# Adjacency build of a two-layer graph network: key patterns in runs of four tiles

### Which function is being tuned?

```python
deg_out = jnp.clip(segment_sum(ones, src, n), 1.0); deg_in = jnp.clip(segment_sum(ones, dst, n), 1.0)
norm = jax.lax.rsqrt(deg_out[src] * deg_in[dst])
msg = (x[src] @ W1 + x[src] * x[dst] @ W2) * norm[:, None]
h = x @ W1 + segment_sum(msg, dst, n)            # twice, with a relu between
...
hw = jnp.einsum('nd,rdf->rnf', features, weight_r)
M = segment_sum(hw[etype, src] / deg[dst][:, None], dst, n)
out = x + where(deg > 0, relu(0.2 * features + 0.8 * M), features)
```

### What was edited?

The buffer of key one-hots is laid out as four runs of four tiles, each run with its 98 keys and the four tiles innermost. A tile's moving operand then steps by 4 elements, 8 bytes. DVE's comparison writes the same 1568 elements in that order, from a new constant `iota_key` that holds every key four times; GpSimd makes it once at the start. The weights' buffer `low` stays as it was.

```diff
     g.iota(m.iota_pair[:, :], pattern=[[z.KEYS, 2], [1, z.NB], [z.NB, z.R]], base=0, channel_multiplier=0, **small)
+    g.iota(m.iota_key[:, :, :], pattern=[[1, z.PCOLS], [0, RUN]], base=0, channel_multiplier=0, **small)
     g.iota(m.iota_low[:, :, :], pattern=[[1, P], [0, TILES]], base=0, channel_multiplier=0, **small).then_inc(made, 1)
...
 TILES = 16
+RUN = 4
...
-        keys = sb("key_hot_buf", [P, 2, z.PCOLS, TILES], BF16)
+        keys = sb("key_hot_buf", [P, 2, TILES // RUN, z.PCOLS, RUN], BF16)
...
-                        v.tensor_tensor(keys[:, n % 2, :, :], m.iota_low[:, 0:z.PCOLS, :],
-                                        bcast(m.build_key[:, at], 1, [P, z.PCOLS, TILES]), ALU.is_equal).then_inc(hots, 1)
+                        shape = [P, TILES // RUN, z.PCOLS, RUN]
+                        v.tensor_tensor(keys[:, n % 2, :, :, :], bcast(m.iota_key[:, :, :], 1, shape),
+                                        bcast(m.build_key[:, at].rearrange("p (c j) -> p c j", j=RUN), 2, shape),
+                                        ALU.is_equal).then_inc(hots, 1)
...
-                            mm = t.matmul(bank[g % 2][:, p // 4, col:col + z.PCOLS], low[:, k, :, j], keys[:, k, :, j],
+                            mm = t.matmul(bank[g % 2][:, p // 4, col:col + z.PCOLS], low[:, k, :, j], keys[:, k, j // RUN, :, j % RUN],
                                           start=True, stop=True)
...
+        m.iota_key = sb("iota_key", [P, z.PCOLS, RUN], BF16)
```

### What does the profiler show before the change?

How to read it: one execution, slowest core, us unless ns; L and a number is a source line. 1 busy time by engine, 2 the same in 40 slices (tenths; PEclk the granted TensorE clock), 3 DMA queues, 4 the chain that set the end, 5 groups by cost and what they waited for, 6 DMA issues and landing times. The chain is left out here.

```text
span 2971.2 us, 60846 instructions
## 1 busy us (share of the span) xinstructions
PE 2791.0 (94%) x22392; PEld 2180.1 (73%) x22392; DVE 1489.3 (50%) x3017; ACT 1423.1 (48%) x2078; POOL 981.9 (33%) x959
## 2 busy tenths in 40 slices
PE   1599999999999989979998989999999999999998
PEld 1476667677777779979985367777777777777777
DVE  6644444444444421140016466666666666666664
ACT  0133333333333320020002378888888888888885
POOL 2000000000000000000000067777777777777771
PEclk9555555555555589969995589999999999999997
DMA  3122222222221279939971622111111111111111
GB/s 98 42 93 92 93 93 92 91 84 90 82 90 76 87 291 363 364 119 359 362 283 58 260 68 50 49 50 49 49 50 49 50 49 50 49 50 49 50 49 36
DMA packets 75745, 334.67 MB, mean 113 GB/s; under 512 B 26422, under 2 KB 28742, under 8 KB 63014
## 3 DMA queue, kind: packets, MB, share of 16 engines
q1 hardware_dynamic: 41610, 268.14, 23.2%
q0 software_dynamic: 31024, 63.60, 8.4%
q10 hardware_dynamic: 3036, 1.93, 0.3%
HBM read 225.22 MB, written 108.38 MB: 112 GB/s over the span
## 5 line engine op out<-in xcount | busy, mean ns | idle before, releaser
L1276 POOL DMA_INDIRECT gathered_rows<-relation_rows,row_index x896 | 925.2, 1033 | 1137.9 <-issue 1137.9
L527 PE MATMUL pair<-key_hot_buf,low_hot_buf 128*128 128x98 bf16 x3136 | 652.2, 367 | 0.9 <-DVE key_hot_buf L481 0.9
L527 PEld LDWEIGHTS pair<-key_hot_buf,low_hot_buf 128*128 128x128 bf16 x3136 | 471.8, 152 | 204.7 <-issue 90.2
L561 ACT CAST a_buf<-pair 128x784 bf16<-128x784 f32 x392 | 318.3, 812 | 608.2 <-PE pair L527 608.2
L479 DVE TENSOR_TENSOR low_hot_buf<-iota_low,pair_low 128x2048 bf16<-128x2048 bf16 x196 | 240.1, 1225 | 524.5 <-PE pair L527 520.7
L1393 PE MATMUL pair_bank<-general_hot_relation,src_index 128*128 128x392 bf16 x1824 | 473.6, 342 | 10.8 <-DVE general_hot_relation L1301 10.1
L824 PE MATMUL sums<-parts,a_in 128*128 128x193 bf16 x4802 | 427.5, 250 | 32.2 <-DMA a_in<-adjacency 31.2
L824 PEld LDWEIGHTS sums<-parts,a_in 128*128 128x128 bf16 x4802 | 419.5, 142 | 40.8 <-DMA a_in<-adjacency 20.6
L1211 ACT CAST pair_fields<-pair_bank 128x784 f16<-128x784 f32 x456 | 337.6, 816 | 146.1 <-PE pair_bank L1393 146.1
L1211 ACT CAST s<-pair_bank 128x784 f16<-128x784 f32 x456 | 337.6, 816 | 75.2 <-PE pair_bank L1393 75.2
L1211 ACT CAST unit_a<-pair_bank 128x784 f16<-128x784 f32 x456 | 332.1, 816 | 0.0
(11 more groups left out here) (202 smaller groups left out, 2878.1 us busy)
## 6 DMA issues: line engine op xcount, KB each, us to landing
a_in<-adjacency SPq DMA_DIRECT2D x98, 1568.0 KB, 8.4
adjacency<-a_buf SPq DMA_DIRECT2D x98, 784.0 KB, 3.3
relation_rows<-tab SPq DMA_DIRECT2D x7, 2048.0 KB, 6.6
gathered_rows<-relation_rows,row_index POOLq DMA_INDIRECT x896
relation_rows<-tab SPq DMA_DIRECT2D x7, 1536.0 KB, 5.3
edge_fields<-edge_field SPq DMA_DIRECT2D x1, 2352.0 KB, 10.9
out<-s SPq DMA_DIRECT2D x1, 1536.0 KB
pair_fields<-edge_fields,pair_row POOLq DMA_INDIRECT x49, 2.7
```

What stands on the lines that cost most here:

```text
L527: mm = t.matmul(bank[g % 2][:, p // 4, col:col + z.PCOLS], low[:, k, :, j], keys[:, k, :, j], start=True, stop=True)
L561: a.copy(a_buf[:, q, :].rearrange("p (c k) -> p c k", c=2), bank[g % 2][:, :, 0:z.KEYS]).then_inc(copied, 1)
L1276: g.indirect_dma_start(rows[:, k, j, :], None, table, bass.IndirectOffsetOnAxis(ap=m.row_index[:, at:at + 1], axis=0)).then_inc(rows_in[k] ...
```

### What were the times without the change?

| | |
|---|---|
| time, median of 3 runs | 2971.91 us (2969.36 to 2975.4) |
| the profiled execution's own time | 2973.22 us |
| its span | 2971.2 us |
| busy PE, DVE, ACT, POOL | 94%, 50%, 48%, 33% |
| the build's pair matmuls start | 111.8 to 1050.0 us |

### What was expected?

TensorE was taken to bound the adjacency build, with DVE's 2.2 us for two groups under its 3 us. Pairs at 107 ns, 79 ns off 3136, save 248 us; predicted 2730 us, range 2560 to 2860.

### Did it help?

Change in run time: -13.9%.

The kernel with the change takes 2558.06 us (median of 4 runs, 2555.3 to 2559.98) against 2971.03 us before: ratio 0.8607, 95% interval 0.8592 to 0.8622, 413 us less. The pair matmuls now start between 110.5 and 632.9 us; they took 938 us before and take 522 us now.

A forecast was written before the change was run, and what follows sets the result against it.

The forecast's parts named there:

- The main cause: In the adjacency build, the moving operand's 32-byte step was held to make a pair take 186 ns instead of 79 ns.
- The step that failed: Granted clock in the adjacency build: columns priced at about 0.80 ns at 0.50; a denser TensorE may get 1.00.
- the likeliest case: Adjacency build: pair paced by its weight load at 107 ns, 79 ns off 3136 pairs, 248 us saved; 2730 us predicted.
- The clock at 1.00: Possibility in the build: a group falls to about 1.2 us, where DVE bounds it, and the whole to about 2570 us.
- The range's lower end: Lower end of the predicted whole-kernel time, 2560 us.
- The term: Pair matmuls of the build: 79 ns off each of 3136 pairs, 248 us, all on TensorE's path.
- The forecast's own estimate for the load: Pair's weight load in the build: 128 columns at 0.80 ns need 103 ns; the recorded 152 ns is a ceiling.
- DVE's comparison of the keys: In the build, DVE's key comparison changes its order, not its size: 1568 elements in 969 ns.
- The rival: In the build, the weight load's step sets the 186 ns; time stays 2972 us, or 2975 with iota; same given 0.08.

### Why was the prediction wrong?

A pair is one load of 128 weight columns and one matmul of 98 columns of the moving operand; a group is eight pairs and two degree matmuls of 392 adjoining columns. The granted clock is a share of 2.4 GHz, and 0.50 is 1.2 GHz.

The main cause is the one that was forecast: TensorE read the moving operand of the pair matmul too slowly, because its elements lay 32 bytes apart. With the step at 8 bytes a pair takes 95 ns in place of 186 at the same granted clock of 0.50, and 3136 pairs give 287 us of the 413. With the 8-byte step put on the weights in place of the moving operand the pair stayed at 180 ns and the kernel at 2954.92 us; with the moving operand's step at 16 bytes, and all else of the change kept, at 181 ns and 2957.92 us.

- **The step that failed is the clock: it was left at 0.50 in the likeliest case (2730 us), and what 1.00 gives stood in that sum as nothing, without a reason.** The clock rose some 6 us into the build, after dense pairs at 95 ns, and was at 0.50 for 61 of its 522 us. Two degree matmuls went from 0.63 to 0.35 us, 99 us in all, and the small matmuls that turn fields gave 30 us: 129 us on top of the 287. With the clock left at 0.50 the layout alone saves 0.73 us on each of 392 groups, 286 us, and would have come to about 2971 - 286 = 2685 us (estimate from these rows).

- **The clock at 1.00 was told of as a possibility, at about 2570 us; that this lies so near the 2558.06 us is partly luck.** The forecast had a group at 1.2 us in place of 2.12 and DVE as its bound; 0.92 us off 392 groups is 361 us, which gives 2611 us and not 2570. The group takes 1.09 us, DVE does not bound it, and the turning of fields, which was not counted, gave its 30 us. The range's lower end, set beside that case, lay 2 us above the measured time.

- **The likeliest case saved 248 us, with the pair paced by its weight load at 107 ns. The term was 39 us too small, and the pace that remains was put on the wrong operand.** The forecast's own estimate for the load was 103 ns; why it took 107 is not said. The pair went to 95 ns, and the weight load was not what paced it: with the weights at 8 bytes too it stayed at 91 ns, though the recorded load fell from 148 to 118 ns. The moving operand still sets the pace. At steps of 32, 16 and 8 bytes the pair took 186, 181 and 95 ns at clock 0.50: a column costs about 1.9 ns from 16 bytes on and half of that at 8. By the same rule 4 bytes would cost 46 ns, but there the pair took 83 ns at clock 0.50 and 68 at 1.00. So the step no longer sets the pace at 4 bytes; what does at 1.00 is not shown. The Trainium skill, "SBUF — State Buffer", section "Door 1: The DMA port swizzle", describes lines of 16 bytes in which at least two accesses must fall for full bandwidth. The runs agree in that the price hardly grows from 16 to 32 bytes (181 and 186 ns); they do not show 8 bytes, where two accesses fall in 16, as free: it costs 92 ns against 68 at clock 1.00 with the weights alike.

- **The clock's rise follows from the denser work, and is no cause of the faster pair.** The kernel with 16-byte steps has the same instructions in the build and stays at 0.50 with 181 ns a pair. The kernel before, with 16 dense matmuls added to each group, goes to 1.00, and its pairs still take 182 ns. So neither a clock that rose for its own reasons nor a cost in clock cycles explains the halving.

- **That DVE's comparison of the keys would keep its time in runs of four was right** (968 ns against 969), **and DVE stays just behind TensorE.** Its two comparisons for two groups are recorded with 1225 and 968 ns, but they overlap: where they run without a wait the next two start 2.03 us later (108.37 and 110.40 us in the kernel after), and two groups take 2.18 us on TensorE. TensorE is still the limit by a little, for with the pair at 91 ns the group went to 1.07 us and the kernel to 2548.80 us.

- **The rival, the weight load's step as the cause of the 186 ns, is refuted**: that step was the same 32 bytes in the runs with 95 and with 68 ns a pair. It is worth 6 ns of the 186.

About 3 us of the 416 us that the build gained are not in the kernel's time: from the last pair on the profiled execution took 1924.3 us after and 1921.2 before. The cause of that is open.

### What carries over to other kernels?

Where a matmul of few columns takes longer from start to start than a dense one of the same width should, look at the byte step of its moving operand, and lay out the tiles so that several neighbouring elements fall into 16 bytes; how short the innermost runs of the engine that writes them may become sets how far that can go (DVE's comparison took 968 ns in runs of four and 1563 in runs of two). When a stage of matmuls at granted clock 0.50 is made denser, price its other matmuls at 1.00 as well, as a case with a sum of its own. Measure a suspected stall at both levels of the clock: a dense filler ahead of it tells time from cycles.

### What did the runs show of the hardware that was not expected?

- The moving operand's step costs time that does not depend on the clock: 186 ns a pair at 0.50 and 182 at 1.00 with 32 bytes, 95 and 92 with 8. With 4 bytes the pair follows the clock: 83 ns at 0.50, 68 at 1.00.
- The weight load does not pay alike: 128 columns at a 32-byte step go by in 68 ns a pair when the moving operand steps by 4 bytes.
- DVE's comparison takes 16-bit operands in innermost runs of four at the same rate as in runs of sixteen (968 and 969 ns for 1568 elements; the weights' comparison of 2048 elements takes 1225 ns in either), but 1563 ns for 1568 in runs of two. It writes its buffer from end to end in each of these kernels, so the price seems to lie in the reading; that was not tested by itself.
- The recorded clock can be wrong for a whole stage: it said 1.00 in a build whose degree matmuls ran at the pace of 0.50 (0.63 us for two). The Trainium skill, "TensorE: Matmul & The Clock Gate", section "Seeing it yourself", warns that these events have been unreliable on this chip; this run shows it. The spacing of a dense matmul in the same stretch is the check.
